# A two-layer graph network on one core: other PSUM banks for pass 0's sums and building products

## The edit

A group's sums in pass 0 go to columns 256 to 511 of bank 4, whose columns 0 to 255 hold the strips; in passes 1 to 3 they stay in bank 5. Building products rotate over banks 2, 3 and 5, so that build t waits for the add of tile t - 3, and no longer of tile t - 2. In pass 0 a group's strips wait until VectorE has added the sums of the group before.

```diff
-        BUILDBANK = 2
+        BUILDBANKS = (2, 3, 5)
+        SUMBANK, SUMAT = (4, 5, 5, 5), (HALVES * D, 0, 0, 0)
+        assert SUMAT[0] + DH * WIN <= 512
+
+        def sum_bank(a):
+            return ps[:, SUMBANK[a], SUMAT[a]:SUMAT[a] + DH * WIN]
...
                 wait(pe, g["kept"], n)
+                if a == 0:
+                    wait(pe, g["acc"], n)
                 for e in range(EACH):
...
-                        ins = pe.matmul(ps[:, 5, h * WIN:(h + 1) * WIN], strips[:, i % 2, u * D + h * P:u * D + (h + 1) * P],
+                        ins = pe.matmul(sum_bank(a)[:, h * WIN:(h + 1) * WIN], strips[:, i % 2, u * D + h * P:u * D + (h + 1) * P],
...
             def build(t):
                 pe.wait_ge(s_oh, t + 1)
-                wait(pe, s_ba, t - 1)
-                pe.matmul(ps[:, BUILDBANK + t % 2, 0:JW], lohot[:, t % TB, :], jhot[:, t % TB, :],
+                wait(pe, s_ba, t - len(BUILDBANKS) + 1)
+                pe.matmul(ps[:, BUILDBANKS[t % 3], 0:JW], lohot[:, t % TB, :], jhot[:, t % TB, :],
                           start=True, stop=True).then_inc(s_bm, 1)
...
-                add(a, start, ps[:, 5, :]).then_inc(g["acc"], 1)
+                add(a, start, sum_bank(a)).then_inc(g["acc"], 1)
...
-                product = ps[:, BUILDBANK + t % 2, 0:JW].rearrange("p (q n) -> p q n", n=SPAN)
+                product = ps[:, BUILDBANKS[t % 3], 0:JW].rearrange("p (q n) -> p q n", n=SPAN)
```

## The computation

```python
def _L0_gnn_ref(x, edge_index, W1, b1, gamma, beta, W2, b2):
    agg = segment_sum(x[src], dst, num_segments=x.shape[0])
    h1 = (agg + x) @ W1 + b1                     # 256 -> 1024
    h1 = relu(batchnorm(h1) * gamma + beta)
    return relu(h1 @ W2 + b2)                    # 1024 -> 256

def layer(h, W, b):                              # three of these in _L1_gnn_ref
    h = h @ W.T
    agg = segment_sum(h[src] * norm[:, None], dst, num_segments=n)
    return relu(agg + b)

x = layernorm(x + _L0_gnn_ref(x, ...))
x = layernorm(x + _L1_gnn_ref(x, ...))
```

## Baseline

| | before |
|---|---|
| median of 3 runs | 2658.21 us (2651.41 to 2666.01) |
| profiled execution: its own time | 2672.67 us |
| profiled execution: its span | 2670.9 us |
| busy PE / DVE / ACT / POOL | 84% / 45% / 42% / 63% of the span |
| PE busy in 200 to 400, 400 to 600, 600 to 800 us | 162.37, 178.37, 161.53 us |
| DVE busy in the same stretches | 149.55, 146.47, 141.82 us |
| mean granted TensorE clock there (share of full speed) | 0.92, 0.98, 0.95 |

### Its profile

One profiled execution on the slowest core, in us unless ns is written; L12 is line 12 of the kernel. 1 busy time (PEld: TensorE's weight loads), 2 busy tenths in 40 slices (PEclk: granted clock), 3 DMA queues, 4 the chain that ended last, 5 costly groups with the idle time before them and its releaser, 6 DMA issues.

```text
span 2670.9 us, 37106 instructions
## 1 busy us (share of the span) xinstructions
PE 2242.3 (84%) x12426; PEld 1652.9 (62%) x12426; DVE 1209.0 (45%) x3288; ACT 1108.6 (42%) x1676; POOL 1670.9 (63%) x1796
## 2 busy tenths in 40 slices
PE   3357888998878889899999789899987898999875
PEld 2124555666555778677777567677765666777653
DVE  6877777676676667113131340222222403232334
ACT  0458733343321555444444334444443343444320
POOL 5556767677673000677767647777775577777743
PEclk9569899999998999899999999999998999999987
DMA  4778888888864798889898988899998888988963
GB/s 130 240 267 264 285 281 293 280 294 293 288 227 137 257 331 299 261 299 323 298 316 294 300 278 267 270 310 306 316 311 289 264 272 275 300 294 296 301 226 112
DMA packets 400879, 730.48 MB, mean 274 GB/s; under 512 B 42967, under 2 KB 209943, under 8 KB 394787
## 3 DMA queue, kind: packets, MB, share of 16 engines
q0 software_dynamic: 86256, 250.72, 29.4%
q1 hardware_dynamic: 159731, 245.54, 26.7%
q10 hardware_dynamic: 154688, 231.65, 25.7%
HBM read 596.95 MB, written 130.77 MB: 272 GB/s over the span
## 4 chain that ended last, share of the span: by engine, by line
PE 56%; DMA 19%; DVE 12%; issue 6%; POOL 2%; ACT 2%; DVEq 2%; SPq 1%; ACTq 0%
PE ps L1275 30%; DMA hbuf<-parts_d 12%; PE ps L1167 6%; PE ps L1111 5%; PE ps L1177 4%; PE ps L1140 4%; DMA xs<-x_d 3%; DMA xs<-in_x_dram 3%; PE ps L1122 2%; DVE vreg L1501 2%; POOL ring L803 2%; PE ps L1259 2%; DVE vreg L1486 1%; PE ps L1129 1%; DVEq L1438 1%
## 5 line engine op out<-in xcount | busy, mean ns | idle before, releaser
L803 POOL DMA_INDIRECT ring<-table_d,idx x1152 | 1098.0, 953 | 495.0 <-issue 343.5
L1275 PE MATMUL ps<-wide,hbuf 128*128 128x512 f32 x4116 | 1052.1, 408 | 94.3 <-DMA hbuf<-parts_d 83.4
L1275 PEld LDWEIGHTS ps<-wide,hbuf 128*128 128x128 f32 x4116 | 769.8, 194 | 320.9 <-DMA hbuf<-parts_d 99.7
L984 ACT CAST wide<-abuf 128x1024 fp32r<-128x1024 uint8 (+1 forms) x588 | 553.4, 942 | 653.2 <-PE ps L1275 649.8
L803 POOL DMA_INDIRECT ring<-in_x_dram,idx x576 | 557.6, 968 | 279.7 <-issue 166.7
L1434 DVE TENSOR_TENSOR acc<-acc,ps 128x256 f32 x216 | 90.7, 420 | 584.6 <-PE ps L1122 569.8
L1111 PE MATMUL ps<-ring,hot 128*32 128x256 f32 x3456 | 251.5, 412 | 45.0 <-DVE place L1448 16.3
L1140 PE MATMUL ps<-wide,hbuf 128*128 128x512 f32 x784 | 242.2, 436 | 38.8 <-DMA hbuf<-parts_d 33.5
L1592 DVE SCALAR_TENSOR_TENSOR vreg<-ps,dinv,bias_bc 128x256 f32<-128x256 f32 (+1 forms) x147 | 64.5, 480 | 457.6 <-PE ps L1177 457.6
L1501 DVE TENSOR_TENSOR vreg<-vreg,ps 128x300 f32 x448 | 208.0, 464 | 88.9 <-PE ps L1129 44.6
L1129 PE MATMUL ps<-vreg 128*128 128x300 bf16 x448 | 143.1, 323 | 104.8 <-DVE vreg L1501 95.8
(11 more groups left out here) (162 smaller groups left out, 1736.2 us busy)
## 6 DMA issues: line engine op xcount, KB each, us to landing
hbuf<-parts_d ACTq DMA_DIRECT2D x84, 1024.0 KB
abuf<-ad_d ACTq DMA_DIRECT2D x63, 1024.0 KB
hbuf<-parts_d ACTq DMA_DIRECT2D x84, 768.0 KB
hbuf<-parts_d SPq DMA_DIRECT2D x196, 256.0 KB
parts_d<-vreg SPq DMA_DIRECT2D x72, 512.0 KB, 6.5
h_d<-ureg SPq DMA_DIRECT2D x23, 1024.0 KB
ureg<-h_d POOLq DMA_DIRECT2D x23, 1024.0 KB, 8.1
ad_d<-vreg SPq DMA_DIRECT2D x28, 800.0 KB, 4.5
```

The costliest lines, as they stand in the source:

```text
L803: pool.indirect_dma_start(out=ring[:, i % slots, j, :], out_offset=None, in_=table[0:N, :], in_offset=at).then_inc(g["rows"][i % slots], 16)
L984: act.copy(wide[:, k % 2, 0:ns, :], one_block(abuf[n % 2][:, 0:ns, :], n % DLOADS, bl)).then_inc(s_wide, 1)
L1275: ins = pe.matmul(ps[:, 2 + 4 * q + h, 0:(n1 - 4 * q) * P].rearrange("p (s n) -> p s n", n=P), hbuf[:, bl, e * D + h * P:e * D + (h + 1) * P],
```

## Forecast, written ahead of the run

The prediction took TensorE and VectorE to limit pass 0 by turns; 15 us gained by the builds' lead less 5 us lost by the strips' wait made 10 us less, 2648 us, range 2628 to 2672 us.

## On the chip

The edit hardly moved the run time (-0.34%).

The changed kernel took 2650.96 us (median of 20 runs, 2634.48 to 2660.67), the kernel before 2658.85 us (20 runs, 2646.02 to 2670.74). The ratio is 0.9966, with a 95% interval of 0.9951 to 0.998: faster by about 9 us, or 0.34%.

The account below looks back on a forecast made before the run.

Parts of the forecast that it names:

- The gain's term: In pass 0's builds, the third bank could return about 75 us of TensorE's wait; a fifth, 15 us, reaches the end.
- The cost's term: In pass 0, a third of 66 strips lose half a microsecond, some 10 us; about half, 5 us, reaches the end.
- The way to the other side: VectorE lags at most groups; nearly all 66 strips lose about 1.0 us, lead unused: near 2680 us; slower chance 0.19.

## Review

### Why the prediction was right, and two of its terms too large

**What it forecast.** 2648 us, 10 us less: 15 us gained by the builds' lead, 5 us lost by the strips' wait. Measured: 9 us less (2650.96 us, ratio 0.9966, 0.9951 to 0.998). Direction, size and range held. The two terms didn't hold as they stood: each was too large by about 5 us, and the errors cancelled. That the net came out so close was luck.

**The main cause** of the outcome is the lead of TensorE's building products over VectorE's adds, whose worth was nearly used up by the second product. With one product in flight instead of three the changed kernel took 2737.70 us, 3.17% above the kernel before, which has two; with three banks but two products in flight it took 0.9991 of the time before (0.9971 to 1.0012); with three 0.9966 and, measured again, 0.9978. So the second product is worth about 80 us and the third under ten. With everything behind pass 0 and the perceptron cut off, the change was worth 7.2 us (means of five runs, standard error 3.3), and without the lead 3.7 of these were lost (standard error 2.5). On one chip, three products in flight with columns written three tiles ahead took 7.2 us less than two (means of twelve runs, standard error 2.1). That the lead reaches the end is shown by the 80 us and by this last pair; that all of the 9 us are the lead is not shown, since the medians of single kernels scatter by several us.

**The gain's term was mis-sized.** The prediction held that up to 75 us of TensorE's wait could be returned, each build starting 0.46 us earlier (34 us in all) and those at a register read another 1.5 us (41 us), and that a fifth, 15 us, would reach the end. The idle time ahead of builds fell by only 21.0 us (104.8 to 83.8), and the end by 9. The waits became fewer, not shorter: 95 waits for the add with 95.8 us became 81 waits for the columns with 82.3 us, 1.0 us each both times. The step that was mis-sized is what a tile of lead gives back: mostly the wait only moves to the next build. VectorE reads registers ahead of every fifth tile's add, and writes the columns of a tile just two tiles ahead of its add. So TensorE gets one build more done ahead of that add and then waits again, at one such place 3.50 us where it had been 3.02. Over pass 0 the builds two and three tiles behind a register read had 47.0 and 11.3 us of the idle time before, and 9.0 and 34.1 after: some 15 us less, where up to 41 had been forecast. All other builds together had some 5 us less, where it was up to 34. Columns written three tiles ahead took another 10.4 us off the builds' idle time, and the kernel's time stayed (0.9959, 0.9938 to 0.9981). This fits the reading that idle time of TensorE in stretches paced by VectorE isn't time of the kernel.

**The cost's term was too large.** The prediction took a third of 66 strips as held up for half a microsecond, 10 us, and half of it as reaching the end. The first part was near: the waits for the add from 130 to 840 us came to 13.4 us, though as 13 waits of 1.0 us, and pass 0 has 72 groups of strips and not 66. The second wasn't: the kernel before with this wait alone took 0.9982 (0.9961 to 1.0002) of its time, at most 0.5 us more. And with the wait taken out of the changed kernel, 15.3 us went ahead of the strips, 9.7 us came back ahead of the builds, and the time was 0.9977 (0.9949 to 1.0004) of that before, no better than the changed kernel's 0.9966. So the wait fell mostly where TensorE was going to wait for VectorE anyway.

**The way to the other side**, that VectorE lags at most groups and the strips lose 1.0 us each, didn't come: from 130 to 840 us 13 of 64 strips waited, the longest 1.9 us. Its price didn't add up either: 66 strips at 1.0 us, with the lead never used, are 66 us, and the 2680 us named for it is only 22 us above the kernel before; the prediction doesn't say what would give the difference back.

### What to carry to other kernels

A buffer more between two engines that take turns can be worth much while there is only one (here some 80 us), and little once another thing in the chain (here the columns written two tiles ahead, behind a register read) binds at the same place; ask what ends the wait next before counting its whole length as a gain. A wait that falls on an engine which is ahead of its partner can cost nothing, as here within the scatter of the runs: look at whether it would wait at the next instruction anyway. And where a gain is under half a per cent, the traces of single executions differ by more; compare medians of many runs: with the change undone, with a larger dose of the same thing, and with the kernel cut to the stage.

### What the hardware showed that was not expected

Where VectorE reads five registers ahead of the add of a built product, it can stand idle five to seven times as long as the add takes: at one such place 2.48 us before and 3.21 us after, ahead of an add of 0.47 us. That isn't the price of each read. In the first 860 us of the kernel before, VectorE stood idle 31 times ahead of these adds without waiting for anything that the profile shows, for 42.9 us in all, the longest 2.9 us. All but one of these are among the 90 adds with a read; the timeline shows no idle time ahead of 38 of the 90.

The same code scatters by microseconds between executions: pass 0 of the changed kernel ended at 873.3 and 880.3 us, and passes 1 to 3 took from 1521.0 to 1538.4 us over the kernels that leave them alone.

In the three kernels cut behind the perceptron the granted clock of the first 200 us was 0.61, 0.63 and 0.92 of full speed (the kernel before, the changed one, and the changed one whose builds wait for the same adds as before), a mix of its two levels, 1.2 and 2.4 GHz. The stretches (length, then busy time of PE, PEld, DVE, ACT, POOL, the clock, DMA share, GB/s), in that order:

```profile
0.00:200.00 200.00, 79.67 (x524) 44.41 (x528) 154.51 (x435) 70.83 (x115) 112.82 (x156) 0.61 0.66 212
```

```profile
0.00:200.00 200.00, 81.33 (x535) 45.15 (x536) 154.74 (x437) 72.35 (x118) 112.42 (x156) 0.63 0.66 212
```

```profile
0.00:200.00 200.00, 83.01 (x533) 45.44 (x534) 155.86 (x438) 70.95 (x115) 113.57 (x156) 0.92 0.66 212
```

TensorE got through 524 and 535 products at the lower clock and 533 at the higher one, so the clock didn't decide how far it came. VectorE was busy for 155 of the 200 us each time, which fits that it sets the pace there; that it does is not shown.
